# An early-fusion transformer layer on one core: Q and K ahead of V in each slot, row work behind the evacuations, a reordered start with three weight stages, and a last expert product that gives token rows

## The chip, the core and the metric

The kernel runs on one core of one Trainium2 chip. The metric is the device time of one execution in microseconds. The engines are named as in the profile: PE is TensorE's matmul (PEld its weight load), DVE is VectorE, ACT is ScalarE, POOL is GpSimd, SP is SyncE, which only starts transfers here.

## The reference

There are 32 images of 96 x 96 x 3 and 32 texts of 32 tokens of 256 numbers. All is float32.

```python
patches = _patchify(x, 16)                         # 32 x 36 x 768
tok = einsum('bnd,de->bne', patches, W) + b
h = concatenate([cls, tok], axis=1) + pos_embedding
h = layernorm(h) * gamma + beta                    # 37 tokens
h = concatenate([h, txt], axis=1)                  # 69 tokens
# attention, 16 heads of 64, relative position bias
q, k, v = n @ Wq, n @ Wk, n @ Wv                   # n = layernorm(h)
h = h + softmax(q k^T / 8 + bias) v @ Wo
# 8 experts of 64 channels, the best 2 of each token weighted by softmax
u, v = n2 @ Wu[e], n2 @ Wv[e]                      # n2 = layernorm(h)
h = h + sum over the best 2 of w_e * (silu(u) * v) @ Wo[e]
```

## The kernel before

Four images make a **group**: 276 token columns, or 3 tiles of 92 token rows. There are 8 groups, and 8 pairs of heads for each, so 64 steps `m` of attention. Every fp32 product of weight size is made as three fp32r products of high and low parts (`three`, L373 to L376): high by high, low by high, high by low. High parts are made by a cast (mostly ACT), low parts by a subtraction (mostly DVE).

The program is software-pipelined by hand. A **body** `b` is one round of 8 **slots** `n`, one slot for each step `m = 8b + n`; `slot_jobs` gives the dense products of a slot in two lists, `first` and `second`. In each slot PE runs, in this order: the scores of step m+2 (`scores`, L483), the context of step m (`context`, L503), `first`, the transposes of the probabilities of step m+1 (`probs_transposed`, L491), `second`. The same body does other stages for three groups: the front layer norm of the next group (`xf`), the two halves of the output projection (`woa` for this group, `wob` and `aback` for the one before), and for the group before the router (`logit`, `wT`, `mix`), the experts (`u`, `v`) and the last product (`down`, then `yback`, one body later still, which transposes the product to token rows). A slot is named below by its n: slot 4, slot 5.

Dense products take three PSUM banks in turn (`psD`, `Job.bank` is the number of the job modulo 3), so a product may start when the job three places ahead of it in the order has been evacuated (semaphores `taken`). Most evacuations are ACT's (`dense` of its block), some are DVE's: `wob`, `aback`, `yback`, `u` (L702), `mix` (L707) and the low parts of `xf`, `xb`, `logit`, `wT`. `scores` waits until Q and K of its step are evacuated.

The softmax of a step goes round the engines: DVE adds the bias and takes the maximum (L858, L863), POOL subtracts it (L967), ACT takes the exponential (L643), DVE sums and inverts (L894, L896), POOL multiplies (L982). DVE and POOL do the row work of layer norms, router and gating in between; the place of each in a slot is written out by hand in the blocks of the engines.

Weights come from HBM in 17 pieces. SP loads a piece into one of two stages (`load_piece`), ACT casts its high part (L534), DVE subtracts its low part (L661 with `Wqkv_lo`, `Wo_lo`, ...), both at the end of the slot that `split_at` names; a stage is loaded again once the piece has been split. Ahead of the loop stand the token products of the first two image tiles (`tok`, L394 and L395), the class row (`cls_rows`), the layer norms of the first rows, and the bias table, which goes through HBM. ACT starts the small transfers (L607), in the order in which they stand there.

```python
first = pair_job("vback", m + 1) + pair_job("vT", m + 2)
...
split_at = {(-1, 2): [0, 1], (-1, 4): [2], (-1, 5): [3], (-1, 6): [4], (-1, 7): [5],
```

## Time and profile before

| | |
|---|---|
| runs | 592.08, 593.14 (median), 593.70 us |
| the profiled execution | 593.4 us, its span 591.7 us |
| PE busy | 524.8 us, 89% of the span |
| DVE, ACT, POOL busy | 346.3 (59%), 297.2 (50%), 219.2 us (37%) |
| chain that ended last, by engine | PE 77%, DVE 9%, issue 5%, POOL 3%, ACT 3%, DMA 2% |
| granted TensorE clock, mean | 0.952 |
| DMA | 20.11 MB, mean 34 GB/s |

A profile's times count from the start of its span. "Busy" counts matmuls whose ends are modelled, so a stretch in which matmuls follow one another without a gap is read from start to start. The idle time in brackets behind a row is that of its engine just ahead of the instruction, with what ended it; "issue" there means that the profile shows no instruction that ended just then.

### The profile page before, as it was taken

The numbers are of one execution on the slowest core, as the hardware profiler recorded it, in microseconds if no ns is written. First come the engines' busy times: TensorE is split into PE (matmuls) and PEld (weight loads), VectorE is DVE, ScalarE is ACT, GpSimd is POOL, SyncE is SP. The second block draws the span as 40 slices with busy tenths as digits, with TensorE's granted clock in tenths as the row PEclk, the third lists the DMA queues.
The fourth block names the chain that finished last, engine by engine and source line by source line (L and its number), as shares of the span: only waits on it lengthen the run. The fifth ranks groups of instructions, "written<-read, shape, count | busy, mean of one in ns | idle before, by whom it ended". The sixth has DMA issues, their size and how long they took to land.

```text
span 591.7 us, 13697 instructions
## 1 busy us (share of the span) xinstructions
PE 524.8 (89%) x5434; PEld 486.5 (82%) x5434; DVE 346.3 (59%) x798; ACT 297.2 (50%) x704; POOL 219.2 (37%) x232
## 2 busy tenths in 40 slices
PE   4258988999999999999999999999999999999574
PEld 3257878988898998999898889998898889898574
DVE  2536574778536854577546854577456754666331
ACT  1236656465545655366635554465535554655121
POOL 2205343435243434334433524244423434345022
PEclk9659989999999999999999998999899999999877
DMA  8332222110001000110011000200010000100000
GB/s 231 100 107 84 82 61 65 38 31 17 1 15 62 20 1 1 49 37 11 1 32 46 20 1 2 63 22 12 1 36 14 11 1 6 35 2 3 19 0 20
DMA packets 14101, 20.11 MB, mean 34 GB/s; under 512 B 2305, under 2 KB 10422, under 8 KB 14006
## 3 DMA queue, kind: packets, MB, share of 16 engines
q1 hardware_dynamic: 13219, 18.44, 10.7%
q10 hardware_dynamic: 818, 0.79, 0.5%
q8 instruction: 44, 0.72, 0.5%
q14 instruction: 20, 0.16, 0.1%
HBM read 15.15 MB, written 5.13 MB: 34 GB/s over the span
## 4 chain that ended last, share of the span: by engine, by line
PE 77%; DVE 9%; issue 5%; POOL 3%; ACT 3%; DMA 2%; DVEq 0%; ACTq 0%; SPq 0%
PE psD L374 15%; PE psD L375 14%; PE psD L376 14%; PE psS L483 7%; PE psC L503 6%; PE psD L419 6%; PE psT L491 5%; PE psD L394 4%; POOL sT_lo L978 2%; PE psD L435 2%; DVE xn_text L750 1%; PE psD L395 1%; DVE sm L894 1%; DVE prob L858 1%; DVE above L819 1%
## 5 line engine op out<-in xcount | busy, mean ns | idle before, releaser
L982 POOL TENSOR_TENSOR prob<-prob,rc 69x552 f32<-69x552 f32 x64 | 73.7, 1152 | 177.1 <-DVE rc L896 177.0
L374 PE MATMUL psD<-XT_hi,Wqkv_hi 128*128 128x276 f32 x384 | 125.8, 328 | 12.4 <-DVE XT_lo L661 6.8
L967 POOL TENSOR_TENSOR prob<-prob,mx 69x552 f32<-69x552 f32 x64 | 72.1, 1126 | 113.7 <-DVE mx L863 113.7
L375 PE MATMUL psD<-XT_lo,Wqkv_hi 128*128 128x276 f32 x384 | 113.4, 295 | 0.0
L376 PE MATMUL psD<-XT_hi,Wqkv_lo 128*128 128x276 f32 x384 | 112.7, 293 | 0.0
L894 DVE TENSOR_REDUCE sm<-prob 69x8 f32<-69x552 f32 x64 | 46.3, 723 | 101.5 <-ACT prob L643 101.0
L374 PEld LDWEIGHTS psD<-XT_hi,Wqkv_hi 128*128 128x128 f32 x384 | 74.9, 195 | 14.4 <-issue 7.2
L375 PEld LDWEIGHTS psD<-XT_lo,Wqkv_hi 128*128 128x128 f32 x384 | 75.1, 195 | 0.0
L376 PEld LDWEIGHTS psD<-XT_hi,Wqkv_lo 128*128 128x128 f32 x384 | 74.6, 194 | 0.0
L858 DVE TENSOR_TENSOR prob<-psS,bias 69x552 f32<-69x552 f32 x64 | 46.5, 727 | 37.6 <-PE psS L483 36.7
L483 PE MATMUL psS<-K,Q 64*69 64x69 f32 x1024 | 48.9, 231 | 15.8 <-issue 15.8
L483 PEld LDWEIGHTS psS<-K,Q 64*69 64x69 f32 x1024 | 40.3, 140 | 26.0 <-issue 23.7
L623 ACT CAST ctxT_hi<-psC 128x276 fp32r<-128x276 f32 x64 | 24.8, 388 | 65.5 <-PE psC L503 65.4
L633 ACT COPY PT<-psT 69x552 f32<-69x552 f32 x64 | 39.2, 612 | 26.1 <-PE psT L491 22.4
L863 DVE TENSOR_REDUCE mx<-prob 69x8 f32<-69x552 f32 x64 | 46.3, 724 | 2.2
L503 PE MATMUL psC<-PT,V 69*64 69x69 f32 x1024 | 45.7, 231 | 0.8 <-ACT PT L633 0.8
L561 ACT COPY V<-psD 69x512 f32<-69x512 f32 x64 | 37.2, 582 | 13.6 <-PE psD L419 13.6
L643 ACT ACTIVATE prob<-prob 69x552 f32<-69x552 f32 x64 | 42.6, 665 | 2.5 <-POOL prob L967 2.5
L491 PE MATMUL psT<-ident,prob 69*69 69x69 f32 x512 | 43.4, 229 | 0.0
L419 PE MATMUL psD<-ident,vT 128*69 128x128 f32 x256 | 43.1, 292 | 0.0
L491 PEld LDWEIGHTS psT<-ident,prob 69*69 69x69 f32 x512 | 41.9, 145 | 0.3 <-POOL prob L982 0.3
L503 PEld LDWEIGHTS psC<-PT,V 69*64 69x64 f32 x1024 | 36.5, 137 | 5.6 <-issue 1.1
(151 smaller groups left out, 1170.5 us busy)
## 6 DMA issues: line engine op xcount, KB each, us to landing
xt<-xp SPq DMA_DIRECT2D x9, 384.0 KB, 3.3
stage<-wqkv SPq DMA_DIRECT2D x8, 384.0 KB, 4.2
out<-act_f SPq DMA_DIRECT2D x8, 276.0 KB
h_res<-h SPq DMA_DIRECT2D x4, 276.0 KB
xt<-h SPq DMA_DIRECT2D x4, 276.0 KB
text<-txt SPq DMA_DIRECT2D x8, 128.0 KB, 2.1
h<-txt SPq DMA_DIRECT2D x8, 128.0 KB
stage<-wup SPq DMA_DIRECT2D x4, 256.0 KB, 2.7
```

Source lines behind the costliest of these rows:

```text
L374: pe.matmul(out_ap, w[0], x[0], start=first, stop=False)
L375: pe.matmul(out_ap, w[0], x[1], start=False, stop=False)
L376: return pe.matmul(out_ap, w[1], x[0], start=False, stop=last)
L419: mm = pe.transpose(ps[0:S, P * b:P * b + P], vT[:, S * b:S * b + S], ident[:, :])
L483: mm = pe.matmul(psS[0:S, h, at], Q[m % 2][r, at], K[m % 2][r, at], start=True, stop=True)
L491: mm = pe.transpose(psT[0:S, h, S * b:S * b + S], prob[m % 2][:, GB * h + b, :], ident[0:S, 0:S])
L503: mm = pe.matmul(psC[r, 0, at], V[m % 2][:, b, r], PT[:, h, at], start=True, stop=True)
L858: dve.tensor_tensor(prob[m % 2][:].rearrange("p (h b) k -> p h b k", h=2), psS[0:S, :, 0:COLS].rearrange("p h (b k) -> p h b k", b=GB), bi ...
L863: dve.tensor_reduce(mx[m % 2][:], prob[m % 2][:], AX.X, ALU.max).then_inc(max_ready, 1)
L894: dve.tensor_reduce(sm[m % 2][:], prob[m % 2][:], AX.X, ALU.add).then_inc(sum_ready, 1)
L967: pool.tensor_tensor(pr[:], pr[:], mx[m % 2][:].unsqueeze(2).to_broadcast((S, 2 * GB, S)), ALU.subtract).then_inc(shifted, 1)
L982: pool.tensor_tensor(pr[:], pr[:], rc[m % 2][:].unsqueeze(2).to_broadcast((S, 2 * GB, S)), ALU.mult).then_inc(probs_ready, 1)
```

## The change

`slot_jobs` is written as a table in which Q and K of step m+3 come ahead of the probabilities' transposes in every slot, and V's two jobs (`vback`, `vT`) behind them, in slot 5 the other way round. `yback` is gone: `down` now takes the token columns as the stationary operand (92 columns) and moves 256 columns of `Wdown`, in 36 products instead of 24, so that its result has token rows and DVE adds the residual out of PSUM. The second half of `woa` moves from slot 6 to slot 5. On ACT the exponential moves; on DVE the row work of slots 2 to 5 moves behind evacuations. At the start the small transfers have another order, gamma and beta come as one row each and are spread over the partitions by a product with ones, PE is given 20 and 36 transposes whose results nobody reads (`keep_clock`), the first token stages are done in one slot, and pieces have three stages, of which the third is `act_f`.

```diff
-    first = pair_job("vback", m + 1) + pair_job("vT", m + 2)
-    second = qk
+    v = pair_job("vback", m + 1) + pair_job("vT", m + 2)
...
+    first, second = {
+        0: (qk + [("wob", k, 0)], [("wob", k, 1)] + v),
+        1: (qk + [("aback", k, 0), ("aback", k, 1)], tok + v),
+        2: (qk, v + [("xb", k, 0), ("xb", k, 1)]),
+        3: (qk + [("logit", k, 0), ("u", k, 0), ("v", k, 0)], [("u", k, 1), ("v", k, 1)] + v),
+        4: (qk + [("u", k, 2), ("v", k, 2)], [("u", k, 3), ("v", k, 3)] + v),
+        5: (v + [("xf", f, 0), ("xf", f, 1), ("woa", a, 0)] + qk, [("woa", a, 1)]),
+        6: (qk + [("wT", k, 0)], v + [("mix", k, i) for i in range(FT)]),
+        7: (qk, v + [("down", k, 0), ("down", k, 1)]),
+    }[n]
...
-BODIES = range(-1, GROUPS + 2)
+BODIES = range(-1, GROUPS + 1)
...
-        split_at = {(-1, 2): [0, 1], (-1, 4): [2], (-1, 5): [3], (-1, 6): [4], (-1, 7): [5],
-                    **{(0, n): [6 + n] for n in range(SLOTS)}, (1, 0): [14], (1, 1): [15], (1, 2): [16]}
+        later = {**{(0, n): [6 + n] for n in range(SLOTS)}, (1, 0): [14], (1, 1): [15], (1, 2): [16]}
+        hi_at = {(-1, 1): [0], (-1, 2): [1, 2], (-1, 5): [3], (-1, 6): [4], (-1, 7): [5], **later}
+        lo_at = {(-1, 4): [0], (-1, 5): [1, 2], (-1, 6): [3, 4], (-1, 7): [5], **later}
...
-                if i >= 2:
-                    sp.wait_ge(piece_split, i - 1)
+                if i >= STAGES:
+                    sp.wait_ge(piece_split, i - STAGES + 1)
...
-                    for t in range(FT):
-                        if i == 0:
-                            pe.wait_ge(s_lo, g * FT + t + 1)
-                        mm = three(ps[:, 0:COLS], [w[:, t, P * i:P * i + P] for w in Wdown],
-                                   [x[:, t, :] for x in sT], t == 0, t == FT - 1)
+                    for t in ((0, 1), (2,))[i]:
+                        rows, at = slice(RT * t, RT * t + RT), D * (t % 2)
+                        for f in range(FT):
+                            if t == 0:
+                                pe.wait_ge(s_lo, g * FT + f + 1)
+                            hi, lo = (x[:, f, rows] for x in sT)
+                            pe.matmul(ps[0:RT, at:at + D], hi, Wdown[0][:, f, :], start=(f == 0), stop=False)
+                            pe.matmul(ps[0:RT, at:at + D], hi, Wdown[1][:, f, :], start=False, stop=False)
+                            mm = pe.matmul(ps[0:RT, at:at + D], lo, Wdown[0][:, f, :], start=False, stop=(f == FT - 1))
...
+            def keep_clock(count):
+
+                for _ in range(count):
+                    pe.transpose(psS[:, 1, 0:P], ident[:, :], ident[:, :])
+
+            pe.wait_ge(masks_made, 1)
+            keep_clock(20)
+            pe.wait_ge(ones_ready, 1)
+            pe.wait_ge(affine_consts, 32)
+            pe.matmul(psT[:, 0, :], ones[:], affine_row[:].rearrange("o a e -> o (a e)"), start=True, stop=True)\
+              .then_inc(affine_done, 1)
             pe.wait_ge(table_consts, 16 * 2)
...
+                    if (b, n) == (-1, 1):
+                        keep_clock(36)
...
-                elif kind == "down":
-                    act.copy(aT[:, i, :], ps[:, 0:COLS]).then_inc(taken[job.bank], 1)
...
+                    for j in first[len(early):]:
+                        dense(*j)
+                        if waiting and (j[0], j[2]) in (("wob", 0), ("u", 0), ("u", 2), ("xf", 1)):
+                            exp(m + 2)
+                            waiting = False
...
-                elif kind in ("aback", "yback"):
+                elif kind in ("aback", "down"):
...
                     if back and n == 7:
-                        for t in range(FT):
-                            pool.wait_ge(s_hi, (b - 1) * FT + t + 1)
...
+                        for t in range(2):
+                            low_part(b - 1, t)
```

ACT, slots 4 and 5 of a body in the middle: before, from the layer norm of a token tile to the copy of K in slot 4.

```order
L595 ACTIVATE xn_tok0<-tokx0,nm_front,rs_front 128x256
L633 COPY PT<-psT 69x552
L636 ACTIVATE gate<-gate 92x24
L555 COPY Q1<-psD 128x276
L643 ACTIVATE prob0<-prob0 69x552
L555 COPY K1<-psD 128x276
L575 ACTIVATE th<-psD 128x276
L579 COPY aT<-psD 128x276
L623 CAST ctxT_hi<-psC 128x276
```

And the same place in the changed kernel, from the copy of Q.

```order
L570 COPY Q1<-psD 128x276
L570 COPY K1<-psD 128x276
L608 ACTIVATE xn_tok0<-tokx0,nm_front,rs_front 128x256
L588 ACTIVATE th<-psD 128x276
L615 ACTIVATE prob0<-prob0 69x552
L592 COPY aT<-psD 128x276
L662 COPY PT<-psT 69x552
L667 ACTIVATE gate<-gate 92x24
L588 ACTIVATE th<-psD 128x276
L592 COPY aT<-psD 128x276
L576 COPY V1<-psD 69x512
L572 COPY vT<-psD 128x276
```

Q and K now come first, the exponential stands behind the first of the slot's `u`, and V's two copies end the slot, so that the next slot's scores no longer come right behind the copy of K.

DVE, slot 4 of the same body, before.

```order
L661 TENSOR_TENSOR ctxT_lo<-psC,ctxT_hi 128x276 [waits ctx_hi]
L750 TENSOR_SCALAR xn_text<-text,mv_front,rs_front 128x256
L819 TENSOR_TENSOR above<-above,same 92x192 [waits top_above,top_first]
L702 SCALAR_TENSOR_TENSOR act_f<-th,psD 128x276 [waits stored,tanh_ready,dense_done]
L823 TENSOR_REDUCE rank<-above 92x24 [waits top_both]
L894 TENSOR_REDUCE sm0<-prob0 69x8 [waits exp_done]
L896 RECIPROCAL rc0<-sm0 69x8 [waits sum_ready]
L702 SCALAR_TENSOR_TENSOR act_f<-th,psD 128x276 [waits stored,tanh_ready,dense_done]
```

And in the changed kernel.

```order
L684 TENSOR_TENSOR ctxT_lo<-psC,ctxT_hi 128x276 [waits ctx_hi]
L725 SCALAR_TENSOR_TENSOR act_f<-th,psD 128x276 [waits stored,tanh_ready,dense_done]
L773 TENSOR_SCALAR xn_text<-text,mv_front,rs_front 128x256
L842 TENSOR_TENSOR above<-above,same 92x192 [waits top_above,top_first]
L846 TENSOR_REDUCE rank<-above 92x24 [waits top_both]
L917 TENSOR_REDUCE sm0<-prob0 69x8 [waits exp_done]
L919 RECIPROCAL rc0<-sm0 69x8 [waits sum_ready]
L725 SCALAR_TENSOR_TENSOR act_f<-th,psD 128x276 [waits stored,tanh_ready,dense_done]
```

The evacuation of the slot's first `u` (`act_f<-th,psD`) has moved ahead of two row operations; that of its second stays behind the sum and the reciprocal.

SP, the start's transfers up to the store of the bias table (`skewed<-RT8`), with the weights' first pieces (`stage<-wqkv`), before.

```order
L322 DMA xt0<-xp 128x768
L323 DMA Wtok<-wtok 128x768
L324 DMA xt1<-xp 128x768
L283 DMA stage<-wqkv 128x768
L301 DMA text<-txt 128x256
L283 DMA stage<-wqkv 128x768
L329 DMA skewed<-RT8 1104x1x137
```

And in the changed kernel.

```order
L317 DMA xt0<-xp 128x768
L318 DMA Wtok<-wtok 128x768
L319 DMA xt1<-xp 128x768
L295 DMA text<-txt 128x256
L277 DMA stage<-wqkv 128x768 x2
L277 DMA act_f<-wqkv 128x768
L324 DMA skewed<-RT8 1104x1x137
```

Three pieces are now asked for ahead of the bias table's store, the third into `act_f`. On ACT's queue `posb` and `btok`, for which the first token product waits, stood fourth and fifth and now stand eighth and ninth, behind the class row and the table.

## Rows read from the trace of the kernel before

**Rows 1.** Windows: length, busy PE, PEld, DVE, ACT, POOL, granted clock, DMA

```profile
15.00:40.00 25.00, 8.98 (x49) 7.28 (x48) 10.34 (x31) 6.09 (x15) 2.85 (x4) 0.59 0.34 100
255.00:320.00 65.00, 62.45 (x676) 58.06 (x675) 41.02 (x95) 34.87 (x85) 26.15 (x27) 1.00 0.08 22
```

**Rows 2.** Timeline: start us, us, instruction, idle ahead; scores' first weight load, one body

```profile
256.50 0.61 PEld L483 LDWEIGHTS psS<-K,Q 64*69 64x69 f32 x16 [0.57 <-issue]
265.38 0.58 PEld L483 LDWEIGHTS psS<-K,Q 64*69 64x69 f32 x16 [0.15 <-issue]
274.21 0.58 PEld L483 LDWEIGHTS psS<-K,Q 64*69 64x69 f32 x16 [0.15 <-issue]
281.83 0.61 PEld L483 LDWEIGHTS psS<-K,Q 64*69 64x69 f32 x16 [0.79 <-issue]
290.49 0.58 PEld L483 LDWEIGHTS psS<-K,Q 64*69 64x69 f32 x16 [0.15 <-DVE act_f L707]
299.05 0.58 PEld L483 LDWEIGHTS psS<-K,Q 64*69 64x69 f32 x16 [0.16 <-issue]
...
321.83 0.61 PEld L483 LDWEIGHTS psS<-K,Q 64*69 64x69 f32 x16 [0.57 <-issue]
```

**Rows 3.** Timeline: PE's other waits in the same body, in slots 4, 6, 7

```profile
271.72 0.19 PEld L374 LDWEIGHTS psD<-XT_hi,Wqkv_hi 128*128 128x128 f32 x1 [1.04 <-DVE act_f L702]
...
290.04 0.18 PEld L462 LDWEIGHTS psD<-wT_hi,select 8*128 8x128 f32 x1 [0.75 <-DVE act_f L707]
...
296.19 0.19 PEld L374 LDWEIGHTS psD<-XB_S,Wdown_hi 128*128 128x128 f32 x1 [0.31 <-POOL sT_lo L978]
...
296.93 0.19 PEld L374 LDWEIGHTS psD<-XB_S,Wdown_hi 128*128 128x128 f32 x1 [0.30 <-POOL sT_lo L978]
```

**Rows 4.** Timeline: slot 7's last products, start to start; slot 6's sum behind the exponential

```profile
297.54 0.29 PE L375 MATMUL psD<-sT_lo,Wdown_hi 128*128 128x276 f32 x1
...
298.83 0.29 PE L376 MATMUL psD<-XB_S,Wdown_lo 128*128 128x276 f32 x1
...
288.70 0.72 DVE L894 TENSOR_REDUCE sm<-prob 69x8 f32<-69x552 f32 x1 [2.98 <-ACT prob L643]
```

**Rows 5.** Groups by line: the transposes of aback and yback together

```profile
L435 PE MATMUL psD<-ident,aT 128*92 128x128 f32 x96 | 13.1, 272 | 1.8 <-ACT aT L567 1.1 <-DVE aT L686 0.6
```

**Rows 6.** Timeline: the start, from the first token product to the first Q

```profile
8.26 5.01 PE L394 MATMUL psD<-Wtok,xt 128*128 128x256 f32 x12 [1.10 <-DMA posb<-btok]
...
13.82 2.86 PE L394 MATMUL psD<-Wtok,xt 128*128 128x256 f32 x12
...
18.53 1.81 DVE L661 TENSOR_TENSOR Wqkv_lo<-stage,Wqkv_hi 128x768 fp32r<-128x768 f32 x2
...
26.20 0.69 PE L400 MATMUL psD<-ident,xn_tok 128*128 128x128 f32 x2 [8.66 <-ACT xn_tok L595]
...
31.67 0.83 ACT L534 CAST Wqkv_hi<-stage 128x768 fp32r<-128x768 f32 x1 [5.52 <-DMA stage<-wqkv]
...
34.57 0.57 PE L374 MATMUL psD<-XT_hi,Wqkv_hi 128*128 128x276 f32 x1 [6.83 <-DVE XT_lo L661]
```

**Rows 7.** Timeline: scores' weight loads at the start of bodies 0 and 1, and between

```profile
50.06 0.61 PEld L483 LDWEIGHTS psS<-K,Q 64*69 64x69 f32 x16 [1.91 <-issue]
...
75.97 0.61 PEld L483 LDWEIGHTS psS<-K,Q 64*69 64x69 f32 x16 [1.85 <-issue]
...
102.85 0.61 PEld L483 LDWEIGHTS psS<-K,Q 64*69 64x69 f32 x16 [0.79 <-issue]
```

**Rows 8.** Timeline: the end, last product, its transposes, the sum, the store

```profile
583.58 0.29 PE L376 MATMUL psD<-XB_S,Wdown_lo 128*128 128x276 f32 x1
583.91 0.39 ACT L567 COPY aT<-psD 128x276 f32<-128x276 f32 x1 [1.50 <-PE psD L376]
584.44 0.83 PE L435 MATMUL psD<-ident,aT 128*92 128x128 f32 x6 [0.57 <-ACT aT L567]
585.09 1.02 DVE L695 TENSOR_TENSOR act_f<-psD,xt 92x512 f32<-92x512 f32 x2 [6.34 <-PE psD L435]
```

More of the change, by code:

```diff
@@ L124 @@
 RUNS = [runs_of(t) for t in range(XTILES)]
-RUNS_UPTO = [sum(len(r) for r in RUNS[:t + 1]) for t in range(XTILES)]
+RUNS_UPTO = [sum(len(RUNS[i]) for i in range(t % 2, t + 1, 2)) for t in range(XTILES)]
 def build(nc, xp, txt, wtok, btok, cls, pos, gamma, beta, wqkv, wo, table, gatew, wup, wdown, onehot, h0, skewed, out):
@@ L317, in store_out @@
                 for i in range(2):
-                    job = Job("yback", g, i)
+                    job = Job("down", g, i)
                     sp.wait_ge(taken[job.bank], job.before + 1)
@@ L349, in _ @@
                 if b == 1:
-                    for i in range(14, len(pieces)):
-                        load_piece(i)
-                if b == 0:
-                    for i in range(6, 9):
+                    for i in range(15, len(pieces)):
                         load_piece(i)
@@ L357, in _ @@
                 if b == 0:
-                    load_piece(9)
-                    load_piece(10)
+                    for i in range(9, 11):
+                        load_piece(i)
                 if b + 2 < XTILES:
@@ L366, in _ @@
                 if b == 0:
-                    for i in range(12, 14):
+                    for i in range(12, 15):
                         load_piece(i)
+            store_out(GROUPS - 1)
             sp.wait_ge(stored, 16 * GROUPS)
@@ L532, in piece @@
             def piece(i):
-                act.wait_ge(piece_loaded[i % 2], 16 * (i // 2 + 1))
+                act.wait_ge(piece_loaded[i % STAGES], 16 * (i // STAGES + 1))
                 act.copy(pieces[i][1], staged(i)).then_inc(piece_hi, 1)
             def dense(kind, g, i):
-                if kind in ("wob", "aback", "yback", "mix"):
+                if kind in ("wob", "aback", "mix", "down"):
                     return
@@ L623, in _ @@
                         act.copy(ctxT[0][:, m % PAIRS, :], psC[:, 0, 0:COLS]).then_inc(ctx_hi, 1)
-                    for j in first:
+                    early = [j for j in first if j[0] in ("q", "k") and n != 5]
+                    for j in early:
+                        if back and n == 2 and j[0] == "k":
+                            normalise_back(b - 1)
                         dense(*j)
-                    if back and n == 2:
+                    if back and n == 2 and not early:
                         normalise_back(b - 1)
@@ L667, in dense @@
             def dense(kind, g, i):
-                if kind in ("tok", "q", "k", "vT", "vback", "woa", "v", "down"):
+                if kind in ("tok", "q", "k", "vT", "vback", "woa", "v"):
                     return
@@ L865, in _ @@
                         shift_of("back", b - 1)
-                    if front and n == 3:
-                        for t in tiles:
-                            tok_affine(t)
                     if front and n == 4:
@@ L875, in _ @@
                         normalise_back(b - 1)
+                    if front and n == 2:
+                        for t in tiles:
+                            tok_stats(t)
+                    for j in first:
+                        dense(*j)
+                    if front and n == 2:
+                        for t in tiles:
+                            tok_affine(t)
+                    if back and n == 3:
+                        top2_compare(b - 1)
                     if front and n == 4:
@@ L896, in _ @@
                         dve.reciprocal(rc[m % 2][:], sm[m % 2][:]).then_inc(recip_ready, 1)
+                    if back and n == 1:
+                        back_stats(b - 1)
                     for j in second:
                         dense(*j)
-                    if front and n == 2:
-                        for t in tiles:
-                            tok_stats(t)
                     if back and n == 3:
@@ L983, in _ @@
                                            ALU.mult).then_inc(probs_ready, 1)
+                    if back and n == 1:
+                        power("back", b - 1)
                     if back and n == 3:
```

163 lines of the change are left out of this document (75 added, 88 removed).

## The prediction

> **What bounds the kernel now.** I read the busy shares first, then the middle of the program, then its two ends. PE is busy 89% of the span and carries 77% of the chain that ended last; no other engine passes 59%. In the 65 us of one body in the middle PE is busy 62.5 us at the full clock [rows 1], so only what PE does, or what it waits for, can change that stretch. The starts of the slots are read from the scores' first weight loads: from 256.50 to 321.83, one body takes 65.33 us [rows 2]. The bracket behind each row is the idle time ahead of it. About 0.15 us is what the change of instruction costs at every slot; two are longer: 0.79 at the end of slot 5 and 0.57 at the end of slot 2 [rows 2]. There PE stands at the scores, and the last product ahead was K's, whose copy has to end first. Inside the slots stand 1.04 us in slot 4 (K's product waits for its bank, which a `u` held until DVE took it), 0.75 us in slot 6 (the last `mix` waits for DVE's work on the first), and two waits of 0.3 us in slot 7 for POOL's low parts [rows 3]. Together these are 3.8 us of the 65.33. There are six such bodies (b = 1 to 6); body 0 has no work of a group behind it, and body 7 and the one behind it thin out.
>
> The ends are another matter. From 15 to 40 us PE is busy 9 of 25 us and the granted clock is 0.59 on average, mostly its lower level, 1.2 of 2.4 GHz [rows 1]. The chain of the start can be followed [rows 6]: the first token product waits for a small transfer until 8.26 and takes 5.0 us; the second, at the full clock, 2.9; DVE then splits two weight pieces (1.81 us) ahead of the tokens' affine step; the transposes of the first rows start at 26.20; ACT waits 5.5 us for the third piece, which stands ahead of their evacuation; the first Q starts at 34.57. The loop's first bodies start at 50.06 and 102.85, with idle times of 1.91 and 1.85 us ahead of scores at 50.06 and 75.97 [rows 7].
>
> **The change, part by part.** The sum is made against the profiled execution, 593.4 us (a span of 591.7 and 1.7 around it); the median of the runs is 0.3 lower.
>
> *Body: Q and K ahead of V.* At the end of slot 5 another output product (second half of `woa`, twelve matmuls) now lies between K and the next scores: at 0.129 us each (ten steps from 297.54 to 298.83 [rows 4]) 1.5 us, which covers the copy of K. The 0.79 goes. In slot 7 V's two jobs lie ahead of `down`, and POOL makes two low parts ahead of its subtraction: the two waits of 0.31 and 0.30 go. In slot 2 K is no longer last, but `xb` is, and its second half takes the bank of `vback`, whose copy on ACT stands behind two rows of layer norm, K's copy, the probabilities and the exponential. I leave the 0.57 where it is: the wait changes its cause. Slot 6 likewise: the last `mix` still waits for DVE's evacuation of the first, which stands behind the sum, and the sum behind the exponential (2.98 us of waiting there now [rows 4]), which ACT now does after copying the probabilities. The 0.75 stays. In slot 4 the first `u` is evacuated ahead of two row operations, but the second still stands behind the sum, and V's product now needs its bank; three jobs and the transposes lie between, as before. I take 0.3 off the 1.04. The bounds of these five are all of them gone, and none.
>
> *Body: the last product.* `yback` and its copies go: six transposes, of 96 which take 13.1 us [rows 5], 0.8 us. DVE's sum stays, ACT loses two copies. Against that, 24 matmuls of 276 columns become 36 of 256: 24 x 0.129 = 3.1; 36 x 0.129 x 256/276 = 4.3, thus +1.2 us. If a matmul costs the same at 256 columns it is +1.5; the smaller weight load (92 columns) was hidden before and I give it nothing. So this part alone costs PE 0.4 us a body: I expect the rewrite of the product to pay only at the edges.
>
> *Six bodies.* -0.79 - 0.61 - 0.3 - 0.8 + 1.2 = -1.3 us each, together -7.8. Bounds per body: +0.4 if every wait comes back somewhere else, -3.4 if all 3.8 us go.
>
> *Body 0.* It takes 52.8 us [rows 7]. The steady body without its waits is 61.5; without `wob`, `u`, `v`, `down` (96 matmuls, 12.4 us) and the router's small work (some 4 us) this leaves 45, so some 7.8 us are waits. Of these the copy of K at the slot's end is now covered by V's two jobs. What remains is the weights' splitting, which DVE still does at the slot's end ahead of the next step's bias sum. I take 3 of the 7.8, with 0 and 7 as bounds.
>
> *Start.* Four terms. (a) The transfers' order: ahead of `btok` the two queues had issued 1920 KB (two token tiles, the token weights, one piece), and the product started at 8.26, so 232 KB per us. Now text, two more pieces and the class rows (960 KB) are ahead as well: 2880 / 232 = 12.4, later by 4.1. (b) With transposes of PE's own ahead of it the first product is taken at the full clock: 2.9 instead of 5.0. Both are ready some 1.6 us later than before. (c) The affine step no longer waits behind the 1.81 us of pieces: the transposes of rows start at about 26.0. (d) Their evacuation no longer waits for the third piece, asked for at the start instead of behind the token stores: ACT can start near 27.0 and the first Q near 29.1, 5.5 earlier than 34.57. From there to body 0 before took 15.5 us, nearly 9 of them at the low clock: 30 products, which by the ratio of the two token products (5.0 to 2.9) lose 2.8 us, and the 1.91 ahead of 50.06. I take 4.0. Splitting pieces 3 and 4 can stand in the way, as they are loaded only once a stage is free. The start together: -9.5, between -12 and -2.7 (b and the 4.0 missing).
>
> Of (b) the rows show only that the second product, behind a busy PE, ran at the full clock; no stretch of transposes alone lies ahead of a rise. The Trainium skill, "TensorE: Matmul & The Clock Gate" (Part 4: PE-mode transpose), says that transposes don't bring the full clock as matmuls do, and by it the added 56 would buy nothing: rival A's time.
>
> *End.* From the last product (583.58) to DVE's sum (585.09) go a copy, transposes and two more waits: 1.5 us [rows 8]. The longer product gives back 1.2, more at the low clock. I take 0, between -1 and +1.5.
>
> Sum: 593.4 - 9.5 - 3.0 - 7.8 = 573.1 for a profiled execution, 572.8 for the median.
>
> **Rivals.** A, *the transposes don't hold the clock.* For it: nothing in the trace shows that they do. Against it: scores and transposes make up much of a body at clock 1.00 [rows 1]. The start then gains 2.7 only, with 6.8 lost: 579.6, near 580.
>
> B, *the waits really go.* Q and K first gives every evacuation more time, and row work no longer stands between a bank and its evacuation. All 3.8 us go in six bodies (-3.4 each, -20.4) and 6 in body 0: 593.4 - 9.5 - 6 - 20.4 = 557.5. Against it: slot 6 keeps its chain, slot 2's ACT work is no less.
>
> C, *slower: V's product becomes the wait.* In slots 3 and 4 V's product takes the bank of the slot's second `u`, which DVE evacuates behind row work, sum and reciprocal. If PE waits 2 us in each (as long as the longest now, 1.91 [rows 7]), a body gets 4.0 - 1.3 = 2.7 longer, 16.2 in six, against 12.5 won at the start and in body 0: 597. It decides from 2.1 us a body on. Against it: in slot 4 DVE's queue up to that evacuation is no longer than before, when PE waited 1.04.
>
> That all comes out within 0.3% (1.8 us, about what a measurement can tell) needs C at half strength.
>
> **How the numbers follow.** My forecast has 0.52, A 0.22, B 0.16, C 0.06, no change 0.04. A and B both lie below 592, so faster is 0.90; C gives slower 0.06, the rest same. The range reaches from 561 (between the forecast and B) to 584 (A with the body's bounds half used), and leaves some 2 in 10 out.
>
> **What would show it.** The first token product starts later, near 12 us, and takes 2.9 us; the first Q starts near 29; the windows' granted clock from 15 to 40 is well above 0.59. In a middle body the scores at the end of slot 5 have no long idle time, slots 2 and 6 keep theirs, and a body is near 64.0 us. The 36 matmuls of the last product step at about 0.12 us. Wrong it is if the clock at the start stays low, if the bodies are under 62.5 or over 65 us, or if V's product has PE's longest wait.

## The result, and the profile after

The change took 584.85 us in the median of four runs (584.29 to 586.88), against 593.42 us of the kernel before (592.08 to 594.19) beside it: a ratio of 0.986, 95% interval 0.984 to 0.989. That is 8.6 us less where 20.6 were forecast: a gain clear of the spread of the runs, but under the 2% from which I call a kernel faster. 584.85 also lies above the range that was forecast. The profiled execution took 585.26 us, its span 583.4 us. Read from the scores that begin a body, the spans split so:

| stretch | before | forecast | after | difference |
|---|---|---|---|---|
| start, up to the first Q | 34.57 | -5.5 | 29.44 | -5.1 |
| first Q to body 0 | 15.49 | -4.0 | 13.37 | -2.1 |
| body 0 | 52.79 | -3.0 | 52.11 | -0.7 |
| bodies 1 to 6 | 393.90 | -7.8 | 390.55 | -3.4 |
| body 7 to the end of the span | 94.95 | 0 | 97.93 | +3.0 |

Every line but the first is short of its forecast. These lines of the profile's page show the whole: busy time, and PE's busy tenths and granted clock in 40 slices.

```profile
PE 541.2 (93%) x5540; PEld 499.8 (86%) x5540; DVE 329.3 (56%) x798; ACT 292.3 (50%) x689; POOL 215.8 (37%) x233
...
PE   6778899999999999999999999999999999899575
...
PEclk8989999999999999999899989999999989898877
```

PE is busy 93% of a shorter span, but busy at the lower clock is no gain. The windows of [rows 1] after the change (columns as there):

```profile
15.00:40.00 25.00, 18.87 (x137) 15.80 (x136) 13.38 (x36) 9.70 (x23) 4.94 (x5) 0.92 0.44 112
255.00:320.00 65.00, 64.27 (x683) 59.84 (x683) 37.61 (x94) 34.32 (x84) 26.12 (x27) 0.97 0.08 23
```

From 15 to 40 us the granted clock rose from 0.59 to 0.92. In the middle it fell from 1.00 to 0.97. The slots of body 3, by the scores' weight loads, answer to [rows 2]:

```profile
225.88 0.58 PEld L483 LDWEIGHTS psS<-K,Q 64*69 64x69 f32 x16 [0.17 <-issue]
...
248.46 0.58 PEld L483 LDWEIGHTS psS<-K,Q 64*69 64x69 f32 x16
257.37 0.58 PEld L483 LDWEIGHTS psS<-K,Q 64*69 64x69 f32 x16
265.38 0.58 PEld L483 LDWEIGHTS psS<-K,Q 64*69 64x69 f32 x16
273.86 0.58 PEld L483 LDWEIGHTS psS<-K,Q 64*69 64x69 f32 x16
280.71 0.58 PEld L483 LDWEIGHTS psS<-K,Q 64*69 64x69 f32 x16 [0.15 <-DVE act_f L730]
291.14 0.58 PEld L483 LDWEIGHTS psS<-K,Q 64*69 64x69 f32 x16 [0.17 <-issue]
```

Slot 4 takes 8.01 us where it took 8.83, slots 5 and 6 together 15.33 where they took 16.28, slots 0 to 2 22.58 where they took 22.78. Slot 7 takes 10.43 instead of 8.56. In body 5 it takes 8.92, and that body 63.75 us in all; in bodies 2, 3, 4 and 6 it takes 10.43 to 10.47 and the body 65.3. The cause shows where slot 6 of body 2 ends, in the timeline of PE:

```profile
213.50 0.39 PE L458 MATMUL psD<-wT_hi,select 8*128 8x276 f32 x1
213.73 0.28 PE L459 MATMUL psD<-wT_lo,select 8*128 8x276 f32 x1
214.12 0.39 PE L458 MATMUL psD<-wT_hi,select 8*128 8x276 f32 x1
...
214.97 0.39 PE L458 MATMUL psD<-wT_hi,select 8*128 8x276 f32 x1
...
215.41 0.72 PE L483 MATMUL psS<-K,Q 64*69 64x69 f32 x16
216.06 0.71 PE L505 MATMUL psC<-PT,V 69*64 69x69 f32 x16
...
217.09 0.43 PE L373 MATMUL psD<-XT_hi,Wqkv_lo 128*128 128x276 f32 x1
217.32 0.43 PE L371 MATMUL psD<-XT_hi,Wqkv_hi 128*128 128x276 f32 x1
```

Four mixes (`select`, 8 rows deep) run from 213.50 to 215.41, then scores and context; at 217 the products of Q and K step 0.23 us instead of 0.126. The windows around it show the lower level, 1.2 GHz:

```profile
213.50:217.00 3.50, 3.35 (x43) 2.60 (x43) 3.09 (x8) 2.51 (x8) 2.34 (x3) 1.00 0.00 0
217.00:220.40 3.40, 3.40 (x21) 3.40 (x20) 1.02 (x2) 0.98 (x3) 2.79 (x4) 0.50 0.00 0
220.40:225.80 5.40, 5.40 (x48) 5.31 (x46) 1.61 (x3) 1.94 (x4) 1.11 (x1) 1.00 0.01 3
```

I call this a **drop**; one costs 10.45 - 8.92 = 1.53 us. The kernel before had two, of 0.80 and 0.74 us in slot 7 (bodies 4 and 5), partly hidden in the waits of [rows 3].

Body 0 has a wait of its own. A timeline of ACT, DVE and PE there:

```profile
44.74 1.47 DVE L684 TENSOR_TENSOR Wqkv_lo<-act_f,Wqkv_hi 128x768 fp32r<-128x768 f32 x1 [0.53 <-ACT Wqkv_hi L549]
46.14 0.72 DVE L882 TENSOR_TENSOR prob<-psS,bias 69x552 f32<-69x552 f32 x1
...
48.83 0.66 ACT L615 ACTIVATE prob<-prob 69x552 f32<-69x552 f32 x1 [1.51 <-POOL prob L991]
49.40 0.56 ACT L576 COPY V<-psD 69x512 f32<-69x512 f32 x1
...
50.02 0.71 PE L505 MATMUL psC<-PT,V 69*64 69x69 f32 x16 [1.50 <-ACT V L576]
```

The context waits 1.50 us for ACT's copy of V. That copy stands behind the exponential, and the exponential behind the bias sum, which DVE does only after the split of a weight piece. Before, the scores waited for K's copy (1.85 us in [rows 7]); with V last, the context waits for V's. PE's idle times ahead of contexts in body 0 are 0.21, 1.50, 0.60 and 1.93 us, and 1.23 at the start of body 1. Slot 4 of body 0 also holds a stretch at the lower clock (granted 0.79 from 67.55 to 75.80); it takes 8.22 us, and 6.71 in e4, which has no such stretch there.

Body 7 has no token tile in slot 1, so its slot 2 comes early. PE's timeline there:

```profile
504.18 0.46 PE L401 MATMUL psD<-ident,xn 92*128 92x92 f32 x3 [0.75 <-ACT K L570]
...
505.72 0.46 PE L401 MATMUL psD<-ident,xn 92*128 92x92 f32 x3 [1.09 <-ACT V L576]
506.11 0.72 PE L483 MATMUL psS<-K,Q 64*69 64x69 f32 x16
```

The row statistics now stand behind the sum on DVE; `xb` waits 0.75 and 1.09 us (slot 2 takes 7.47 us, before 5.84), and slot 3 behind it drops: 10.42 us, before 8.79. Together 3.3 us, about the 3.0 of the end; slots 0 and 1 got 1.4 shorter, and what follows slot 3 got 1.1 longer.

### The profile page after: what moved, and what is told of

The parts are those of the page before. It is cut to its first block, busy times and chain, and to the rows that moved or that the text cites. A ratio compares the mean times of both kernels' runs of the same rounds, so it can differ in the third digit from the quotient of the medians.

```text
span 583.4 us, 13884 instructions
## 1 busy us (share of the span) xinstructions
PE 541.2 (93%) x5540; PEld 499.8 (86%) x5540; DVE 329.3 (56%) x798; ACT 292.3 (50%) x689; POOL 215.8 (37%) x233
## 4 chain that ended last, share of the span: by engine, by line
PE 77%; ACT 8%; DVE 7%; issue 4%; POOL 2%; DMA 1%; ACTq 0%; DVEq 0%
PE psD L371 15%; PE psD L372 12%; PE psD L373 12%; PE psC L505 6%; PE psS L483 6%; PE psD L391 5%; PE psT L493 4%; PE psD L416 3%; PE psD L469 2%; PE psD L470 2%; PE psD L471 2%; ACT prob L615 2%; POOL prob L991 1%; ACT V L576 1%; DVE mx L887 1%
## 5 line engine op out<-in xcount | busy, mean ns | idle before, releaser
L1008 POOL TENSOR_TENSOR prob<-prob,rc 69x552 f32<-69x552 f32 x64 | 72.3, 1130 | 152.3 <-DVE rc L919 152.3
L991 POOL TENSOR_TENSOR prob<-prob,mx 69x552 f32<-69x552 f32 x64 | 70.8, 1107 | 141.5 <-DVE mx L887 141.5
L372 PE MATMUL psD<-XT_lo,Wqkv_hi 128*128 128x276 f32 x384 | 114.8, 299 | 0.0
L373 PE MATMUL psD<-XT_hi,Wqkv_lo 128*128 128x276 f32 x384 | 114.2, 297 | 0.0
L373 PEld LDWEIGHTS psD<-XT_hi,Wqkv_lo 128*128 128x128 f32 x384 | 76.1, 198 | 0.0
L505 PE MATMUL psC<-PT,V 69*64 69x69 f32 x1024 | 46.9, 235 | 5.7 <-ACT V L576 5.6
L483 PE MATMUL psS<-K,Q 64*69 64x69 f32 x1024 | 46.1, 229 | 0.5 <-issue 0.5
L483 PEld LDWEIGHTS psS<-K,Q 64*69 64x69 f32 x1024 | 37.0, 138 | 10.1 <-issue 2.7
L570 ACT COPY Q<-psD 128x276 f32<-128x276 f32 x64 | 24.9, 389 | 39.9 <-PE psD L373 39.9
L576 ACT COPY V<-psD 69x512 f32<-69x512 f32 x64 | 36.9, 576 | 12.4 <-PE psD L416 11.8
```

The source lines that it names most:

```text
L372: pe.matmul(out_ap, w[0], x[1], start=False, stop=False)
L373: return pe.matmul(out_ap, w[1], x[0], start=False, stop=last)
L483: mm = pe.matmul(psS[0:S, h, at], Q[m % 2][r, at], K[m % 2][r, at], start=True, stop=True)
L505: mm = pe.matmul(psC[r, 0, at], V[m % 2][:, b, r], PT[:, h, at], start=True, stop=True)
L991: pool.tensor_tensor(pr[:], pr[:], mx[m % 2][:].unsqueeze(2).to_broadcast((S, 2 * GB, S)), ALU.subtract).then_inc(shifted, 1)
L1008: pool.tensor_tensor(pr[:], pr[:], rc[m % 2][:].unsqueeze(2).to_broadcast((S, 2 * GB, S)), ALU.mult).then_inc(probs_ready, 1)
```

## The experiments

All stand against the kernel before on the same chip. "Bodies" is bodies 1 to 6 together and "drops" the bodies among 2 to 6 with a lengthened slot 7, both from the profiled execution. Other executions of the same kernel can have other drops: in the four of the change the mean granted clock was 0.946 to 0.958, the longest at the lowest.

| run | median us | ratio, 95% interval | body 0 at | body 0 | bodies | drops |
|---|---|---|---|---|---|---|
| the change | 584.85 | 0.986 [0.984, 0.989] | 42.8 | 52.1 | 390.6 | 4 of 5 |
| e1 | 597.39 | 1.001 [0.997, 1.005] | 42.0 | 52.2 | 406.9 | 5 |
| e2 | 584.42 | 0.984 [0.981, 0.987] | 42.1 | 50.2 | 392.5 | 4 |
| e3 | 588.62 | 0.991 [0.988, 0.994] | 43.5 | 53.7 | 390.5 | 4 |
| e4 | 587.22 | 0.990 [0.986, 0.993] | 42.2 | 53.6 | 389.1 | 1 |
| e5 | 582.02 | 0.979 [0.975, 0.984] | 43.2 | 52.1 | 389.2 | 2 |
| e6 | 581.80 | 0.980 [0.976, 0.984] | 43.7 | 52.6 | 386.0 | 0 |
| e7 | 584.75 | 0.985 [0.981, 0.988] | 43.5 | 54.6 | 389.4 | 1 |
| e8 | 582.70 | 0.980 [0.976, 0.983] | 42.8 | 53.1 | 390.6 | 5 |
| e9 | 584.28 | 0.985 [0.982, 0.988] | 39.8 | 49.3 | 394.6 | 4 |
| e10 | 570.67 | 0.961 [0.959, 0.964] | 42.1 | 50.2 | 379.9 | 0 |
| e11 | 568.42 | 0.958 [0.956, 0.961] | 41.7 | 50.5 | 380.4 | 0 |
| e12 | 569.69 | 0.958 [0.956, 0.961] | 42.2 | 50.2 | 377.0 | 0 |
| e13 | 596.48 | 1.002 [1.000, 1.005] | 42.3 | 54.2 | 400.1 | 5 |
| e14 | 584.55 | 0.983 [0.980, 0.986] | 43.6 | 54.6 | 387.8 | 0 |
| e15 | 567.27 | 0.954 [0.951, 0.957] | 41.7 | 49.6 | 377.5 | 0 |

By the 2%, e10, e11, e12 and e15 are faster than the kernel before; e5, e6 and e8 are unclear; all others, the change among them, count as the same.

**e1, V's product behind the mixes.**

```diff
-        6: (qk + [("wT", k, 0)], v + [("mix", k, i) for i in range(FT)]),
+        6: (qk + [("wT", k, 0)], v[:1] + [("mix", k, i) for i in range(FT)] + v[1:]) if 0 < b < GROUPS - 1 else
+           (qk + [("wT", k, 0)], v + [("mix", k, i) for i in range(FT)]),
```

> Theory (the low clock in slot 7 follows the order in slot 6): in the changed kernel the four mix products, which multiply 8 rows, stand directly ahead of the scores and the context, and in four of the six middle bodies the granted clock drops to its lower level in slot 7, which then takes 10.45 us instead of 8.92. With V's product (six full matmuls) put behind the mixes the drop goes: slot 7 at 8.9 us in all six, four times 1.53 = 6.1 us less, some 579 us instead of 584.9; up to 0.9 us a body can come back where the first mix now waits for the evacuation of wT. Rival (the drops come with a PE that is busy without a pause, wherever the mixes stand): slot 7 still takes about 10.4 us in three or more bodies, 584 to 586 us.

It went the other way: no run under 590.49 us. The mixes lost the cover of V's product and now wait for banks; in body 3 they take 2.46 us, and every one of the six bodies drops. The runs reach from 590 to 602 us and the profile is of one of the longest, so only the direction is used. The place in slot 6 matters; my remedy was wrong.

**e5, no pauses among the mixes.** ACT copies both products of V ahead of the exponential in slot 6, and DVE takes the first mix ahead of the sum.

```diff
...
+                    if back and n == 6:
+                        dense("mix", b - 1, 0)
                     if alive(m + 2):
                         dve.wait_ge(exp_done, m + 3)
...
```

> Slot 6's order on PE stays; ACT copies both products of V ahead of the exponential there, and DVE evacuates the first mix ahead of the sum, so that no mix waits for a bank. Theory (the clock drops in slot 7 because PE pauses among the small mix products; the kernel with longer pauses there dropped in all six bodies, and twice as long): the mixes take 1.1 to 1.3 us instead of 1.9, slot 6 some 6.2 us, and the drops (slot 7 at 10.45) come in at most two of six bodies: 577 to 581 us. Rival (the 8-row products alone bring the drop, or it comes at fixed intervals): three or four drops stay, and only the 0.6 us a body is won, 581 to 583 us.

The mixes take 1.50 us instead of 1.91 and two bodies drop instead of four. The number of drops is the theory's, the time (582.02) the rival's, since slot 3 of body 1 drops as well (12.02 us, 8.93 in the change): this alone doesn't tell pauses from small products.

**e6, two mixes in slot 6, two in slot 7.**

```diff
-        6: (qk + [("wT", k, 0)], v + [("mix", k, i) for i in range(FT)]),
-        7: (qk, v + [("down", k, 0), ("down", k, 1)]),
+        6: (qk + [("wT", k, 0)], v + [("mix", k, 0), ("mix", k, 1)]),
+        7: (qk + [("mix", k, 2), ("mix", k, 3)], v + [("down", k, 0), ("down", k, 1)]),
...
```

> The third and fourth mix product move from the end of slot 6 to slot 7, behind its Q and K products. Theory (the drop needs the long row of small products and pauses, mixes then scores then context): two short rows with full matmuls between bring no drop, slot 7 without its 1.5 us more, bodies 63.8 us or less, 577 to 581 us; the low parts of the last two mixes may make the last product wait up to 0.5 us. Rival (it comes wherever small products stand, or at fixed intervals): four drops stay, now behind either row, 584 to 587 us.

No body from 2 to 6 drops; each takes 63.74 to 63.78 us. The window that answers to the middle one:

```profile
225.00:290.00 65.00, 64.31 (x696) 59.86 (x694) 38.30 (x96) 34.61 (x83) 26.75 (x28) 1.00 0.08 22
```

That is 6.1 us in bodies 2 to 6. In the medians 3.0 of it show, so the time (581.80) misses the theory's range. In the profiled execution, the longest of the run (585.89 us), body 1 lost 1.5 behind slot 2 (10.46 in slot 3) and body 7 dropped for longer (13.45 in slot 3).

**e13, the small products doubled,** on top of e5's edit.

```diff
...
-                    pe.matmul(ps[:, 0:COLS], select[:, i, :], wT[0][:, :], start=True, stop=False)
+                    for again in range(2):
+                        pe.matmul(ps[:, 0:COLS], select[:, i, :], wT[0][:, :], start=True, stop=False)
+                        if again == 0:
+                            pe.matmul(ps[:, 0:COLS], select[:, i, :], wT[1][:, :], start=False, stop=True)
...
```

> Each mix product is computed twice in its bank, which does not change the output: 16 small products instead of 8, with the evacuations as in the run without pauses in slot 6, so slot 6 takes 1 us more (some 7.4 us). Theory (small products of 8 rows, one behind the other, bring the clock down, whether PE pauses or not): at least four of six bodies drop in slot 7, by more than 1.3 us each: 588 to 594 us. Rival (pauses bring it down): with the pauses filled no more than two of six bodies drop: 584 to 588 us.

All bodies drop, though PE doesn't pause: it is busy 4.00 of the 4.00 us ahead of the fall, the sixteen small products of body 3 step about 0.13 us one behind the other, and the clock is at the lower level right behind. First the row's two ends, then the windows:

```profile
284.14 0.39 PE L459 MATMUL psD<-wT_hi,select 8*128 8x276 f32 x1
...
286.14 0.28 PE L462 MATMUL psD<-wT_lo,select 8*128 8x276 f32 x1
...
282.00:286.00 4.00, 4.00 (x38) 3.82 (x37) 1.49 (x3) 3.13 (x7) 0.65 (x1) 1.00 0.02 4
286.40:289.70 3.30, 3.30 (x38) 3.04 (x38) 2.77 (x6) 1.51 (x4) 3.03 (x4) 0.50 0.00 0
```

Against e5, from which only the doubling differs, the drops go from two to five: pauses aren't needed. The median, 596.48 us, lies above the theory's range. Pauses that lengthen such a row (e1) or stand elsewhere (body 7's slot 2) go ahead of drops too. But a row of middling length doesn't decide alone: with the same slot 6, four of five bodies drop in the change, five in e8 and only one in e4, where slot 7 is shorter. What else does isn't settled.

**e2, V's copy ahead of the exponential up to body 0.**

```diff
+                    late = waiting and b <= 0
-                    if waiting:
+                    if waiting and not late:
                         exp(m + 2)
...
                     for j in second:
                         dense(*j)
+                        if late and j[0] == "vback":
+                            exp(m + 2)
+                            late = False
...
```

> Theory (in body 0 PE waits for ACT's copy of V, which stands behind the exponential, which stands behind DVE's bias sum and the weights' splitting): with ACT's copy of V ahead of the exponential in body 0 and the slots ahead of it, the context's waits of 1.50, 0.60 and 1.93 us there shrink, and the 1.3 us ahead of the first context of body 1; 2 to 5 us less in all, 580 to 583 us. Rival (V's product itself is late, or the exponential that is now later makes the transposes of the probabilities wait as long): body 0 stays near 52 us, 584 to 586 us.

The context's waits in slots 1, 3 and 4 went; one of 1.35 us came in slot 5, and in four slots the transposes of the probabilities wait 0.45 to 0.63 us for POOL, as the rival had it in part. Body 0 is 2.0 us shorter: slot 4 takes 4.70 us instead of 8.22, without its wait and its stretch at the lower clock, and slots 0, 2 and 5 take 2.1 us more. Body 1's first slot takes 7.82 instead of 9.12. But slot 3 of body 1 takes 12.02 us instead of 8.93, and the time (584.42) is the rival's. The pause of 1.09 us for V's copy ahead of `xb` that stands there doesn't explain it: the change has the same one and no drop, and slot 3 of body 1 also drops in e4, e5, e6 and e13, which leave body 0 alone. The two windows show the drop:

```profile
112.20:116.70 4.50, 3.41 (x52) 2.89 (x50) 3.91 (x11) 4.20 (x10) 2.03 (x3) 1.00 0.03 8
117.20:123.90 6.70, 6.70 (x35) 6.70 (x35) 3.33 (x8) 1.90 (x5) 1.33 (x2) 0.50 0.07 18
```

**e9, the splits a slot later,** behind DVE's bias sum and maximum.

```diff
-        lo_at = {(-1, 4): [0], (-1, 5): [1, 2], (-1, 6): [3, 4], (-1, 7): [5], **later}
+        lo_at = {(-1, 4): [0], (-1, 5): [1, 2]}
+        lo_next = {(-1, 7): [3, 4], (0, 0): [5], **{(0, n): [5 + n] for n in range(1, SLOTS)},
+                   (1, 0): [13], (1, 1): [14], (1, 2): [15], (1, 3): [16]}
...
+                    for i in lo_next.get((b, n), ()):
+                        piece(i)
```

> DVE makes the low part of each weight piece from the fourth on a slot later, behind the bias sum and the maximum of that slot, instead of ahead of them. Theory (in the start and in body 0 the splitting stands ahead of the bias sum, so the exponential, and behind it V's copy on ACT, are late; POOL's product of 2.58 us at 38.33 is slowed by two splits beside it): the wait of 2.35 us ahead of the transposes at 40.96 falls below 1.3, the context's waits of 1.50 and 1.93 in body 0 fall below 0.7, and the first slot of body 1 takes 7.8 us instead of 9.12; 3 to 6 us in all, 579 to 582 us if the low-clock stretches stay. Rival (the pieces' arrival or the splits' own 0.95 to 1.47 us on DVE are what counts, wherever they stand): 584 to 586 us.

In part: body 0 begins 3.0 us earlier (the wait of 2.35 is 0.87) and is 2.8 shorter; slot 4, again without the stretch at the lower clock, takes 5.41 us instead of 8.22. The context's waits stay at 1.47, 0.53, 0.61 and 1.46; with e2 this says that the place behind the exponential makes V's copy late, not the split alone. Body 1 took 3.9 us more (slot 3: 13.33), and the time, 584.28, is the rival's.

**e8, slot 2.** V's copy ahead of the exponential in slot 2, and body 7's statistics ahead of the sum.

```diff
...
+                    if back and n == 1 and b == GROUPS - 1:
+                        back_stats(b - 1)
                     if alive(m + 2):
                         dve.wait_ge(exp_done, m + 3)
...
```

> In slot 2 ACT copies V ahead of the exponential (all bodies), and in body 7 the row statistics stand ahead of the sum on DVE, and their power ahead of the product with the reciprocals on POOL, as before. Theory (the last product of slot 2, the second half of xb, waits for V's copy; in body 7, where slot 1 is short, it waits for the statistics, and the low clock in slot 3 there follows that pause): the 0.76 in slot 2 falls to 0.2 or less, six times 0.5 = 3 us; body 7's slot 2 falls from 7.47 to about 6 and its slot 3 from 10.42 to 8.9, 3 us more: 579 to 581 us, if the drops in slot 7 stay as they are. Rival (the exponential that is now later makes the transposes of the probabilities wait, and the drops move elsewhere): 583 to 586 us.

Slot 2 falls from 6.00 to 5.44 in bodies 2 to 6, body 7's from 7.47 to 6.11, and its slot 3 to 8.90 without a drop: the end is 3.0 us shorter, as expected. But now bodies 1 to 6 all drop, so together they take what they took, and 582.70 us lies between the two expectations.

**e3, no transposes at the start.** Both calls of `keep_clock` are left out.

> Both groups of transposes of PE's own at the start (20 and 36) are left out. Theory (they hold the clock from 15 to 40 us, granted 0.92 there): the granted clock in this stretch falls to about 0.6 as in the kernel before, the 30 products between the first Q and body 0 lose about 2.8 us and body 0 starts 3 to 4 us later, 588 us. The first token product ran at the low clock with the transposes too and keeps its 5.2 us. Rival (rival A of the prediction: such transposes don't bring the clock, the token products and the first Q do): body 0 starts within 1 us of 42.8, 584 to 586 us.

The granted clock falls as expected:

```profile
15.00:40.00 25.00, 16.27 (x95) 13.77 (x95) 12.39 (x34) 9.03 (x21) 4.21 (x5) 0.66 0.42 110
```

Body 0 begins only 0.7 us later, though, as the wait for POOL's product shrinks from 2.35 to 0.90; slot 1 of body 0 then drops (11.26, in the change 9.69). The transposes are worth 2.4 us in the profiles, 3.8 in the medians, but where isn't shown: in the runs that leave the start as it is, body 0 begins anywhere from 42.0 to 43.7 us (e1, e6), and slot 1 drops in e4, e8 and e13 too.

**e4, the old last product** (`down` with 24 matmuls and `yback`, as in the kernel before; the diff is that part of the change undone).

> The last expert product as before (24 matmuls of 276 columns, copies by ACT, six transposes), all else as in the change. Theory (the prediction's term: the rewrite costs PE 1.2 us a body and saves 0.8): six bodies get 0.4 us shorter each, 2.4 together, and the end gives back about 0.3: some 582.5 us, unless the lengths of slot 7 shift the low-clock stretches, up to 6 us either way. Rival (the rewrite pays in waits, since ACT loses two copies a body and DVE need not wait for them): 586 to 588 us, with slots 7 and 0 together longer than the 16.7 us they have now at the full clock.

At the full clock a body takes 63.40 us against 63.76, 0.36 less where 0.4 was expected, and slots 7 and 0 together 16.34, so the rival's waits aren't there. The whole takes 587.22 us all the same, as the rival has it: in the profile body 1 has two long drops (12.03 in slot 3, 10.82 in slot 7) and body 0 is 1.5 us longer.

**e7, V first again** in all slots, with `woa`'s second half in slot 6.

> V ahead of Q and K in each slot and the second half of woa in slot 6, as before; the rest as in the change. Theory (the order is what saved the waits of 0.79 for K's copy in slot 5 and 0.8 in slot 4, at 0.5 us more in slots 1 and 2): middle bodies about 1.1 us longer at the full clock, some 64.9, body 0 longer by 0.5 to 1.5; together 6 to 8 us, less up to 4.6 where fewer bodies have a low-clock stretch: 586 to 592 us. Rival (the order buys nothing, the rest of the change does): bodies 63.8 us as in the change, 584 to 586 us.

The bodies are longer than in the change, as the theory has it in kind (64.43 at the full clock, 64.9 expected; body 0 2.5 us longer), yet the time is the rival's, that of the change: one body drops where four do there. As it stood, the new order was worth nothing.

**e10, e11, e12, e15: the edits together.** e10 joins e6, e8 and e2; e11 adds e9, e12 adds e4, e15 both.

> Three edits together: two mixes moved to slot 7; V copied ahead of the exponential in slot 2 of all bodies and in all slots up to body 0; row statistics first in body 7. Theory (each takes away a pause of its own, and without pauses the clock stays): no drop in slots 7 of the bodies, 6.1 us; slot 2 0.56 shorter in six bodies, 3.4; body 7 2.9; body 0 and the first slot of body 1 3.3. 584.9 - 15.7 = 569 us. Rival (with the pauses gone from one place the drops come at another, as in the kernels with one edit): 575 to 580 us.

> The three edits and the later splitting. Theory: as the three, and 1 to 3 us less in the start and in body 0, where the exponential is no longer late: 566 to 568 us. Rival: with V's copy ahead of the exponential the splitting no longer matters, 568 to 570 us, or its late pieces make the first slots wait, above 570.

> The three edits with the last expert product as before the change. Theory (the rewrite costs PE 0.4 us a body, as in the run with the old product alone, 63.40 against 63.76 where the clock was full): 2.4 us less in six bodies, 0.3 more at the end: 2 us under the three edits, some 567. Rival (the rewrite pays): the same or up to 2 us more, 569 to 571.

> The three edits, the later splitting and the old last product. Theory (they add up: later splitting won 2.2 us over the three edits, the old product 1.0): 567 to 568 us. Rival (the order of the weights' pieces and the low-clock stretch in body 0 give one of them back): 568.5 to 570.5 us.

All four beat both kernels. In e10 no body drops and bodies 2 to 6 take 63.20 us each; 14.2 of the 15.7 us expected came. e12's bodies take 62.83, 0.37 less than e10's, and e15's likewise; but the medians of e11 (568.42) and e12 (569.69) fall into their rivals' ranges, and that e11 and e15 begin body 0 0.4 us earlier is within the spread of the starts. e15 meets its theory. The best is e15, 567.27 us, 4.6% (4.3 to 4.9) under the kernel before; its middle window:

```profile
255.00:320.00 65.00, 64.86 (x696) 59.99 (x696) 38.95 (x98) 36.65 (x89) 27.61 (x29) 1.00 0.09 24
```

**e14, V first with split mixes** and body 7's statistics.

> V first in each slot as before, with the split mixes and body 7's statistics of the combination; ACT copies V early anyway in this order. Theory (the order of Q, K and V is worth what its waits show at the full clock: 64.43 against 63.76 us a body, and 2 to 4 us in body 0): middle bodies 64.2 to 64.5, body 0 about 54 instead of 50.2, no drops: 579 to 583 us. Rival (the order is worth nothing): near the combination, 570 to 574 us.

No drops, bodies of 64.42 to 64.60 us, 584.55 us in all: 13.9 us over e10 in the medians. In the profiles it is 11.6, of which 7.9 in the bodies and 4.4 in body 0. So Q and K first (with `woa`'s second half in slot 5) is worth much, but only with the mixes split and V's copies placed for it. The median is 1.5 us above the theory's range, the profiled execution (582.24 us) in it.

## Why the prediction fell short

**Bodies: the sum was right, and the clock wasn't in it.** At the full clock a body went from 65.33 to 63.76 us, -1.57 where I had -1.3. The terms held in kind. K's wait of 0.79 [rows 2] and both waits for low parts [rows 3] went; the rewritten product costs PE 0.36 us a body net (e4, which undoes it; 0.4 predicted). Slot 4's 1.04 went as a whole, where I took 0.3. Slots 1 and 2 gave 0.5 back. The wait at the end of slot 2 changed its cause as forecast, and `xb`'s second half now waits 0.76 us for V's copy where the scores waited 0.57; the other 0.3 is not a single wait. The step that failed is "together -7.8", which multiplied by six a body read at the granted clock 1.00. Now 6 x 63.76, four drops of 1.53 and 1.9 more in body 1, with V's wait at its start and splits still to do, make the 390.6; before it was 6 x 65.33 and 1.9. The prediction spoke of the clock only at the two ends, though two lengthened slots stood in the trace of before. That the drops are the shortfall is shown by e6 and e10, where they are gone and bodies 2 to 6 take 63.8 and 63.2 us; what makes one body drop and the next not is open.

**Body 0: the wait changed its owner.** "The copy of K at the slot's end is now covered" is right. "I take 3 of the 7.8" failed: V's copy, now last on ACT and behind the exponential, made the context wait 4.2 us; before, the scores waited 5.3 us for K's. e2 shows the cause, but also that an earlier copy moves some of the wait to the transposes. Rival C had V as the new wait, but by DVE and a bank in slots 3 and 4; there PE does not wait.

**Start.** Up to the first Q the forecast held (29.44, 29.1 predicted), but not by its terms, and with some luck: in the runs whose start is that of the change the first Q comes between 27.8 (e4) and 30.3 us (e6). PE's timeline:

```profile
2.60 3.74 PE L511 MATMUL psS<-ident 128*128 128x128 f32 x20 [2.60 <-POOL ident L966]
...
9.94 0.63 PE L520 MATMUL psC<-wo_part 32*16 32x137 f32 x2 [2.55 <-DMA wo_part<-table]
10.77 5.22 PE L391 MATMUL psD<-Wtok,xt 128*128 128x256 f32 x12 [0.20 <-DMA posb<-btok]
...
16.55 2.86 PE L391 MATMUL psD<-Wtok,xt 128*128 128x256 f32 x12
...
19.96 4.15 PE L511 MATMUL psS<-ident 128*128 128x128 f32 x36
...
29.44 0.57 PE L371 MATMUL psD<-XT_hi,Wqkv_hi 128*128 128x276 f32 x1 [1.37 <-DVE XT_lo L684]
...
40.96 0.72 PE L493 MATMUL psT<-ident,prob 69*69 69x69 f32 x8 [2.35 <-POOL prob L1008]
42.81 0.72 PE L483 MATMUL psS<-K,Q 64*69 64x69 f32 x16
```

Term (a) was too dear (the product started at 10.77, not 12.4). Term (b) failed: 5.22 us, not 2.9; PE idled 2.55 us ahead of the table's product, and the granted clock was 0.50 from 8.8 to 15.6. In no run does this product take less than 4.18 us, and in e3, without transposes, 5.03. (a) and (b) nearly cancel. The 4.0 behind the first Q became 2.1: the products ran at the full clock from 33 us, but PE then waited 2.35 us for POOL's product, drawn out beside two splits, which the prediction had named as a possible obstacle and given no price. e9 takes 1.5 us of that wait away.

Whether transposes bring the clock, the rows now tell. Of the first twenty, the windows of that line alone hold twelve in the first 2.60 us and nine in 0.70 us from 5.40 on (PE busy, PEld, granted clock):

```profile
2.60:5.20 2.60, 2.60 (x12) 2.60 (x13) 1.00 1.00 393
5.40:6.10 0.70, 0.70 (x9) 0.70 (x7) 1.00 0.99 373
```

They step 0.21 us at first and 0.11 behind 5.4, and nothing but transposes had run. The product with ones that follows takes 1.12 us, and 2.04 in e3, where nothing ran ahead of it:

```profile
6.27 1.12 PE L517 MATMUL psT<-affine_row,ones 1*128 1x512 f32 x2
...
6.38 2.04 PE L516 MATMUL psT<-affine_row,ones 1*128 1x512 f32 x2 [6.38 <-DMA affine_row<-beta]
```

So these transposes brought the full clock. The Trainium skill, "TensorE: Matmul & The Clock Gate" (Part 4: PE-mode transpose), says that transposes don't bring the full clock; this trace disagrees, and rival A's mechanism falls with it, though the clock that they brought didn't last to the token product.

**End.** "I take 0, between -1 and +1.5" failed by body 7, which I had counted with the others: without a token tile its slot 1 is short, the moved row work is late there (1.6 us), and a drop follows (1.6). e8 takes both away. The last product itself gave back 0.3.

Three sums of the prediction are off, and none moves the forecast: the missing term (b) costs 5.0 - 2.9 = 2.1 us, not the 2.8 in rival A and in the start's lower bound, so A's time is 578.9; with (a) and (b) both are ready 2.0 us later, not 1.6; and C gives no change at 2.1 of its 2.7 us, which is more than half strength.

## What to carry to other kernels

A gain that is summed from waits at the full clock should be checked against the clock's own rows: look at what PE runs ahead of every fall, and keep rows of thin products (few rows, as a selection by 8) short and among full ones. When a copy becomes the last of a slot, look at what stands ahead of it on its engine, above all a step that waits for two other engines. Try edits together before judging each: alone e2, e6 and e8 won 0.4, 3.0 and 2.2 us in the medians, together 14.2. Of these the 0.4 isn't clear of the spread.

## What the runs showed of the hardware

DVE's split of a weight piece and POOL's products don't run side by side at full pace, and the one that begins second pays. A split of 128x768 takes 0.94 to 0.96 us by itself; begun behind a product of POOL that still runs it takes 1.47 and 1.91, while that product keeps its 1.11. Once POOL's product began second, behind the first of two splits, and took 2.58, while the splits kept some 0.9 each (timelines of DVE and POOL in the change):

```profile
38.17 1.77 DVE L684 TENSOR_TENSOR Wqkv_lo<-stage,Wqkv_hi 128x768 fp32r<-128x768 f32 x2
...
38.33 2.58 POOL L1008 TENSOR_TENSOR prob<-prob,rc 69x552 f32<-69x552 f32 x1 [1.76 <-DVE rc L919]
...
64.49 1.11 POOL L1008 TENSOR_TENSOR prob<-prob,rc 69x552 f32<-69x552 f32 x1 [1.46 <-DVE rc L919]
64.50 1.91 DVE L684 TENSOR_TENSOR Wo_lo<-act_f,Wo_hi 128x768 fp32r<-128x768 f32 x1
```

The Trainium skill, "GPSIMD Engine Reference" (8. Key points), says that GpSimd shares its SBUF interfaces with VectorE and contends with its instructions of two SBUF inputs, as the split is; the trace agrees and gives the price.

The granted clock of a window that lies ahead of the first recorded change reads 1.00 whatever it is: the windows of the first transposes above read 1.00 at both steps, and in e3 the window around the product of 2.04 us does too. In the kernel before, the first token product of 5.01 us [rows 6] lay in such a window.

The clock fell behind a PE that was busy without a pause (e13), and stayed at 1.00 through bodies 1 to 6 of e10 to e12, e14 and e15, where PE is as busy (64.86 of 65 us in e15) but the mixes stand two and two. How small products and pauses together decide is not shown (e4).
